# A layer of two attentions and experts: the convolution an iteration ahead, routing between attention steps, and a mask product in half arrays

## The chip, the core and the metric

The kernel runs on one core of a Trainium2 chip. Five engines work side by side, each on its own instructions in order: TensorE (PE; its weight loads are shown apart as PEld), VectorE (DVE), ScalarE (ACT), GpSimd (POOL) and SyncE (SP), which issues DMAs. They meet at semaphores. TensorE writes into PSUM, eight banks of 512 floats for each of 128 partitions. The metric is device time in microseconds for the whole kernel; lower is better.

## What is computed

64 sequences of 125 tokens with 256 features become 63 tokens each, and pass through one layer (cut from the reference):

```python
h = conv(x) + conv_b + pairs.mean()          # stride 2, kernel 2
h = layernorm(h) * gamma + beta
a = layernorm(h)                             # first attention: 16 heads, causal, with biases
h = h + softmax(mask(q @ k.T / 4)) @ v @ Wo + bo
n = layernorm(h)
d = n + rmsnorm(attention2(n)) * w_att       # second attention
dense = d + rmsnorm(silu(d @ w1) * (d @ w3) @ w2) * w_ff
probs = softmax(n @ router); top 2 of 8 experts
sparse = rmsnorm(sum(share * expert(n))) * w_moe
out = h + dense + sparse
```

## The kernel before

Tokens are padded to 64 per sequence and handled in G = 8 groups of eight sequences: a group is T = 4 tiles of 128 tokens, two sequences a tile. The order of work is written out by hand for each engine and held together by semaphores; nothing is planned at run time.

The first phase is a software pipeline. In each turn, `half(ga, gb)` does the first part of group `ga` (convolution, first norm and attention, the norm after it) woven with the second part of group `gb` = `ga - 1` (second attention, dense feed-forward, routing, the send of rows to their experts). `half(0, None)` starts it, seven turns of a loop follow (`ga` 1 to 7), and `half(None, 7)` ends it. A second phase runs 72 tiles through the experts (`beat`), and a short third sums and stores.

An attention goes by four steps j, one for each tile. TensorE: `score` (two mask products that lay the mask into two banks, then 16 products of masked keys, `kM`, and queries over row halves of the array), `turn_p` twice (turning probabilities so that keys lie along partitions, into bank 2), `weigh` twice (values, into bank 3). VectorE: `before` (the maximum and the subtraction), `after` (division, into `o`). ScalarE: `exps`, `evac` (copies turned probabilities to `pT`). POOL: `mask_keys`. Then `turn_o` turns `o`, and `project_o` is the output projection.

A turn of the loop on TensorE, before: score of step 0 and values of the second attention; convolution of `ga`, one 128-token tile after each of the first steps, into banks 4 to 7; `turn_o`, `project_o`; `turn_n` of the first norm; queries; `place_rows` (places of rows at their experts, by products with triangular matrices); keys, values; `turn(hd)`, the turned input of the feed-forward; the first score of the first attention; then the first attention's steps woven with `ups` and `down`, the eight units of the feed-forward; last `turn_n(1)`, queries and keys of the second attention and `route`.

VectorE does the convolution's bias (`conv_rows`), both norms (`statistics`, `scale`, `shift`, `normalise`), the routing (`route_top`: ranks of the eight probabilities; `take_places`), `scaled` (an rms norm, which waits for POOL's `rms_power`), `hd` and its low part, and `hidden` (one half of a gated unit, after ScalarE's gate). POOL computes the norms' reciprocal roots (`power`), the sums for y, and issues the sends. SP loads x for the next group and saves y. In the last half, `list_tiles` on VectorE lists the experts' tiles.

The mask before is one product per bank with the identity as weights and the mask, repeated for eight heads, as the 512 streamed columns:

```python
for u in range(U):
    pe.matmul(ps[:, bank + u, :], identr[:], maskr[:], start=True, stop=False, skip_group_check=True)
```

Of the kernel before, what the change touches and what calls it, by code (L numbers as in the profile page):

```python
# [40 lines left out]
LINKS_A, LINKS_B = 17, 27  # L41
# [8 lines left out]
def program(nc, x, rows, cols, ident_in, mask_in, lower_in, before_in, marks_in, own_in, conv_w, attn_w, w1_in, w3_in, w2_in,  # L50
            router_in, ew13_in, ew2_in, out):
    ctx = ExitStack()
    with ctx:
# [65 lines left out]
        identr = s1("identr", [P, P], F32R)  # L119
        maskr = s1("maskr", [P, C * R, SLOT], F32R)  # L120
        mask = s1("mask", [P, SLOT])
# [42 lines left out]
        def s2(name, shape, dt=F32):  # L164
# [37 lines left out]
        names = ("const setup fold conv order_a order_b var vare rstd n hbo nT_ps nT_a "  # L202
# [6 lines left out]
        (s_const, s_setup, s_fold, s_conv, s_order_a, s_order_b, s_var, s_vare,  # L209
         s_rstd, s_n, s_hbo, s_nT_ps, s_nT_a, s_q_ps, s_k_ps, s_q, s_k, s_km, s_v_ps, s_v0, s_v1, s_s_ps,  # L210
# [66 lines left out]

        def alone(a, g):

            return isinstance(g, int) and g == (G - 1 if a else 0)  # L280

        def score_bank(a, g, j):
            return 6 if alone(a, g) and j % 2 else 0
# [13 lines left out]
        def _(sp):  # L297
# [20 lines left out]
            sp.wait_ge(s_conv, T)  # L318
            load_x(1)
            with sp.Fori(0, G - 2) as g:  # L320
                sp.wait_ge(s_conv, g * T + 2 * T)
                load_x(g + 2)
                save_b(g)
# [7 lines left out]
            sp.wait_ge(s_rstd, G * 3)  # L331
# [58 lines left out]
        def _(pool):  # L390
# [9 lines left out]
            def power(g, k):  # L400

                pool.wait_ge(s_var, g * 3 + k + 1)
                pool.tensor_tensor(vare[:], mv[:, :, 1], epsv[:], ALU.add).then_inc(s_vare, 1)  # L403
                pool.wait_ge(s_vare, g * 3 + k + 1)
                pool.tensor_tensor(rstd[:], vare[:], nhalf[:], ALU.pow).then_inc(s_rstd, 1)
# [30 lines left out]
            def half(ga, gb):  # L436
                if gb is not None:
# [3 lines left out]
                    pool.tensor_tensor(y[:], h[:], n[1][:], ALU.add).then_inc(s_y0, 1)  # L441
                if gb is not None:
                    mask_keys(1, gb, 2)
                    mask_keys(1, gb, 3)
                if ga is not None:
                    power(ga, 0)
                    power(ga, 1)
                if gb is not None:
                    rms_power(gb, 0)
# [3 lines left out]
                if gb is not None:  # L453
                    pool.wait_ge(s_y0, gb + 1)
                    pool.wait_ge(s_rt, PRIME + gb * 2 + 1)
                    pool.tensor_tensor(y[:], y[:], rt[:], ALU.add).then_inc(s_y1, 1)
                if ga is not None:

                    pool.wait_ge(s_n, ga * (2 * T) + T)
                    pool.tensor_tensor(h0[:], h0[:], rowv[:, BO:BO + 1, :].broadcast_to([P, T, D]), ALU.add)\  # L460
                        .then_inc(s_hbo, 1)
                    mask_keys(0, ga, 2)
                    mask_keys(0, ga, 3)
                if gb is None:
# [5 lines left out]
                if gb is not None:  # L470
# [17 lines left out]

            pipeline(pool, half)
# [32 lines left out]
        def _(act):  # L522
# [9 lines left out]
            def evac(a, g, j):  # L532
                k = 4 * a + j
                for c in range(C):
                    act.wait_ge(s_pT_ps, g * 16 + 2 * k + c + 1)
# [3 lines left out]
            def evac_n(a, g):  # L539
                for c in range(C):  # L540
                    act.wait_ge(s_nT_ps, g * 4 + 2 * a + c + 1)
                    act.activation(nT[:, c, :], ps[:, c, :], ACT.Copy).then_inc(s_nT_a, 1)  # L542

            def evac_q(a, g):

                bank = 0 if a else 6
# [8 lines left out]
            def evac_v(g):  # L555
                for b in range(2):

                    act.wait_ge(s_v_ps, g * 4 + 2 + b + 1)
                    for s in range(2):
                        rows = slice(SLOT * s, SLOT * s + SLOT)  # L560
                        act.activation(v[1][rows, 2 * b:2 * b + 2, :, s, 0:HD].rearrange("p j h d -> p (j h) d"),
                                       ps[rows, 2 + b, :].rearrange("p (h d) -> p h d", d=HD), ACT.Copy)\
                            .then_inc(s_v1, 1)
# [31 lines left out]
            def half(ga, gb):  # L595
                A, Bh = ga is not None, gb is not None
                if Bh:
                    exps(1, gb, 0)
                    evac_v(gb)
                    for j in range(T):  # L600
                        evac(1, gb, j)
                        if j + 1 < T:
                            exps(1, gb, j + 1)
                    evac_o(1, gb)
                    squares(gb, 0)
                if A:
                    evac_n(0, ga)
                    if not Bh:
                        act.wait_ge(s_setup, 7)
                    evac_q(0, ga)  # L610
# [27 lines left out]
                if A:  # L638
                    evac_n(1, ga)
                if Bh:  # L640
# [5 lines left out]

            pipeline(act, half)


            attention_ended(act)  # L650

            def beat(b, four):
# [15 lines left out]
                if real(b + 1):  # L668
                    act.wait_ge(s_m_ps, b + 2)
                    if not isinstance(b, int) or b >= 1:  # L670
                        act.wait_ge(s_mup_ps, b)
                    act.activation(mT[:, 1 - r, :, :].rearrange("p c k -> p (c k)"), ps[:, 2 + 1 - r, 0:D], ACT.Copy)\
                       .then_inc(s_mT, 1)
# [39 lines left out]
        def _(pe):  # L713
# [8 lines left out]
            def turn(src, bank, done, chunks=C):  # L722
# [848 lines left out]
```

## Time and profile before

| | us |
|---|---|
| median of 3 runs (lowest, highest) | 1309.89 (1306.79, 1310.94) |
| the profiled execution | 1305.38 |
| its span, first to last instruction | 1303.5 |
| TensorE busy | 1165.7 (89%) |
| VectorE busy | 692.8 (53%) |
| ScalarE busy | 452.8 (35%) |
| POOL busy | 397.0 (30%) |
| mean granted TensorE clock | 0.948 |

A granted clock of 1.0 is 2.4 GHz and 0.5 is 1.2 GHz. Matmuls are pipelined, so a matmul's own duration is longer than the distance to the next; sums are made from groups. Waits in square brackets stand before the instruction of the row, with what ended them.

### The profile page before, as it was taken

The numbers are of one execution on the slowest core, as the hardware profiler recorded it, in microseconds if no ns is written. First come the engines' busy times: TensorE is split into PE (matmuls) and PEld (weight loads), VectorE is DVE, ScalarE is ACT, GpSimd is POOL, SyncE is SP. The second block draws the span as 40 slices with busy tenths as digits, with TensorE's granted clock in tenths as the row PEclk, the third lists the DMA queues.
The fourth block names the chain that finished last, engine by engine and source line by source line (L and its number), as shares of the span: only waits on it lengthen the run. The fifth ranks groups of instructions, "written<-read, shape, count | busy, mean of one in ns | idle before, by whom it ended". The sixth has DMA issues, their size and how long they took to land.

```text
span 1303.5 us, 23776 instructions
## 1 busy us (share of the span) xinstructions
PE 1165.7 (89%) x7760; PEld 895.4 (69%) x7761; DVE 692.8 (53%) x1646; ACT 452.8 (35%) x1011; POOL 397.0 (30%) x436
## 2 busy tenths in 40 slices
PE   3878999899989998999999899989995989999966
PEld 2556677677767776777677667767764868888842
DVE  3425734664376347535744563476445246666626
ACT  0413323332333243323332332333242445555523
POOL 1411413150315032302322150315031844444433
PEclk8979999899989998999899999989995989999988
DMA  7001000000000000001000000000031213333446
GB/s 284 1 1 33 14 21 16 32 33 0 16 32 33 0 16 32 33 0 32 16 33 16 32 16 16 16 0 33 0 157 70 70 58 117 122 120 120 129 167 235
DMA packets 38909, 70.82 MB, mean 54 GB/s; under 512 B 6173, under 2 KB 28512, under 8 KB 36960
## 3 DMA queue, kind: packets, MB, share of 16 engines
q1 hardware_dynamic: 27456, 46.19, 10.8%
q0 software_dynamic: 6672, 17.45, 3.6%
q10 hardware_dynamic: 4752, 6.82, 1.4%
q8 instruction: 16, 0.26, 0.1%
q14 instruction: 13, 0.11, 0.0%
HBM read 44.00 MB, written 27.48 MB: 55 GB/s over the span
## 4 chain that ended last, share of the span: by engine, by line
PE 75%; DVE 13%; ACT 6%; issue 4%; DMA 1%; POOL 1%; SPq 0%; POOLq 0%; DVEq 0%; ACTq 0%
PE ps L719 19%; PE ps L877 7%; PE ps L815 5%; PE ps L868 5%; PE ps L798 5%; PE ps L830 4%; PE ps L869 4%; PE ps L870 4%; PE ps L1015 3%; PE ps L1017 3%; PE ps L1016 3%; PE ps L1085 2%; PE ps L789 2%; PE ps L1040 2%; DVE scores L1155 2%
## 5 line engine op out<-in xcount | busy, mean ns | idle before, releaser
L1182 DVE SCALAR_TENSOR_TENSOR gate<-gate,ps 128x512 f32<-128x512 f32 x64 | 44.0, 688 | 182.0 <-ACT gate L576 182.0
L403 POOL TENSOR_TENSOR vare<-mv,epsv 128x4 f32<-128x4 f32 x24 | 4.8, 200 | 438.5 <-DVE mv L1134 438.5
L537 ACT ACTIVATE pT<-ps 128x512 f32<-128x512 f32 x128 | 76.5, 598 | 164.9 <-PE ps L815 164.9
L719 PE MATMUL ps<-nT,attnw 128*128 128x512 f32 x256 | 118.7, 613 | 6.8 <-ACT nT L542 6.8
L877 PE MATMUL ps<-w,hidT 128*128 128x256 f32 x512 | 124.0, 385 | 0.4 <-DVE hidT L1186 0.4
L1153 DVE TENSOR_REDUCE mx<-ps 128x16 f32<-128x1024 f32 x64 | 78.2, 1222 | 73.8 <-PE ps L798 73.6
L868 PE MATMUL ps<-hdT,w 128*128 128x512 f32 x256 | 109.7, 428 | 7.0 <-DVE hdT_low L1383 4.1
L422 POOL TENSOR_TENSOR kM<-kT,colv 128x512 f32<-128x512 f32 x64 | 66.0, 1041 | 156.9 <-DVE kT L1173 75.5
L815 PE MATMUL ps<-ident,probs 128*128 128x128 f32 x512 | 82.8, 285 | 29.8 <-ACT pT L537 12.4
L530 ACT ACTIVATE probs<-scores 128x1024 f32<-128x1024 f32 x64 | 67.7, 1057 | 119.9 <-DVE scores L1155 119.9
L877 PEld LDWEIGHTS ps<-w,hidT 128*128 128x128 f32 x512 | 94.2, 190 | 14.4 <-DVE hidT L1186 0.8
L869 PE MATMUL ps<-hdT_low,w 128*128 128x512 f32 x256 | 102.4, 400 | 0.0
L870 PE MATMUL ps<-hdT,w_low 128*128 128x512 f32 x256 | 101.8, 398 | 0.0
L830 PEld LDWEIGHTS ps<-v,pT 128*64 128x64 f32 x2048 | 71.9, 141 | 36.4 <-issue 19.9
L830 PE MATMUL ps<-v,pT 128*64 128x34 f32 x2048 | 85.2, 230 | 11.9 <-DVE o L1165 8.7
L815 PEld LDWEIGHTS ps<-ident,probs 128*128 128x128 f32 x512 | 56.2, 142 | 52.6 <-ACT probs L530 17.3
L576 ACT ACTIVATE gate<-ps 128x512 f32<-128x512 f32 x64 | 38.1, 595 | 154.0 <-PE ps L870 154.0
L719 PEld LDWEIGHTS ps<-nT,attnw 128*128 128x128 f32 x256 | 48.7, 196 | 62.1 <-issue 52.4
L506 POOL DMA_INDIRECT back<-z,target x72 | 71.6, 995 | 37.3 <-POOL zfence L505 26.3
L719 PE MATMUL ps<-attnw,oT 128*128 128x256 f32 x256 | 75.8, 462 | 5.5 <-ACT oT L568 5.5
L1155 DVE TENSOR_TENSOR scores<-ps,mx 128x1024 f32<-128x1024 f32 x64 | 78.3, 1224 | 2.8
L798 PEld LDWEIGHTS ps<-kM,qE 64*128 64x128 f32 x1024 | 62.1, 187 | 23.2 <-issue 20.3
(163 smaller groups left out, 2389.2 us busy)
## 6 DMA issues: line engine op xcount, KB each, us to landing
m<-sent SPq DMA_DIRECT2D x72, 130.0 KB, 2.1
xT<-in_x SPq DMA_DIRECT2D x32, 256.0 KB, 4.1
zg<-back SPq DMA_DIRECT2D x8, 1024.0 KB, 6.3
wu_whole<-in_ew SPq DMA_DIRECT2D x1, 4096.0 KB, 12.9
my<-y_mid SPq DMA_DIRECT2D x32, 128.0 KB, 2.3
out<-my ACTq DMA_DIRECT2D x16, 252.0 KB
y_mid<-y SPq DMA_DIRECT2D x7, 512.0 KB, 2.9
attnw<-in_attn_w ACTq DMA_DIRECT2D x1, 2048.0 KB, 11.2
```

The costliest lines, as they stand in the source:

```text
L506: pool.indirect_dma_start(out=back[:, :], in_=z[:, k, :], in_offset=None, out_offset=bass.IndirectOffsetOnAxis(ap=target[:, k:k + 1], axis=0),
L537: act.activation(pT[:, c, :], ps[:, 2, :], ACT.Copy).then_inc(s_pT_a, 1)
L719: mm = pe.matmul(dst, left(c), right(c), start=(c == 0), stop=(c == chunks - 1))
L798: mm = pe.matmul(to, qE[a][rows, c, 2 * j + s, :, :], kM[rows, j % 2, c, s, :, :], start=False, stop=True, skip_group_check=True)
L815: mm = pe.transpose(ps[:, 2, P * x:P * x + P], probs[:, C * RR * u + x, :, :], ident[:])
L830: mm = pe.matmul(ps[SLOT * e:SLOT * e + SLOT, 3, at:at + 2 * VW], pT[:, u, P * x + SLOT * e:P * x + SLOT * e + SLOT], v[a][:, j, head(c, r ...
L868: pe.matmul(to, high, hdT[:, k, :], start=(k == 0), stop=False)
L869: pe.matmul(to, high, hdT_low[:, k, :], start=False, stop=False)
L870: mm = pe.matmul(to, low, hdT[:, k, :], start=False, stop=(k == C - 1))
L877: mm = pe.matmul(ps[:, 6 + j // 2, D * (j % 2):D * (j % 2) + D], hidT[:, i % 4, P * j:P * j + P], w2[:, i, :], start=(i == 0 and j % 2 == ...
L1153: link("ab"[a], g, dve.tensor_reduce(mx[:, j % 2, :], by_head, AX, ALU.max))
L1155: dve.tensor_tensor(scores[:].rearrange("p x s k -> p (x s) k"), by_head, mx[:, j % 2, :].unsqueeze(2).broadcast_to([P, H, SLOT]), ALU.sub ...
```

## The change

1. The pipeline gets a third group, `gc` = `ga + 1`. Its convolution is done in the turn of `ga`, in banks 6 and 7 (two tiles a bank), and its two norms (`scale`, `shift`, `own_norm`) between the steps of the first attention of `ga`. Groups 0 and 1 are convolved ahead of the loop; the last turn has none.
2. On TensorE, `turn_n(0)` comes before the second attention's steps, and queries, keys and values of the first attention after its steps 0, 1 and 2. `place_rows` comes before `turn_o`, convolution tiles 0, 1 and 2 around `project_o`, the first score before `turn(hd)`, and convolution tile 3 after it. One `down` moves between the two turns of step 3 of the first attention.
3. Banks change with it: values of the second attention go to 6 and 7 instead of 2 and 3, the first norm's turn to 4 and 5, places to bank 4.
4. On VectorE, `route_top` is parted into `route_rank` and `route_share`, both after step 0 of the second attention. In the last half they stand before `after` of steps 0 and 1.
5. POOL adds the bias of the output projection into `h` early instead of into `h0`; the norms' semaphores are parted, one for each norm.
6. The mask product is parted: for each bank 64 rows of the array, with the mask as weights and the doubled identity as streamed columns.
7. At the end of the last half, the first two expert tiles are turned before the last `down`, and the last `scaled` of VectorE moves into the second beat of the experts.

```diff
         def pipeline(eng, half):
-            half(0, None)
-            with eng.Fori(0, G - 1) as g:
-                half(g + 1, g)
-            half(None, G - 1)
+            half(0, None, None)
+            with eng.Fori(0, G - 2) as g:
+                half(g + 1, g, g + 2)
+            half(G - 1, G - 2, None)
+            half(None, G - 1, None)
...
@@ POOL, half @@
+                if ga is not None:
+                    pool.wait_ge(s_n[0], ga * T + T)
+                    if gb is not None:
+                        pool.wait_ge(s_y0, gb + 1)
+                    pool.tensor_tensor(h[:], h0[:], rowv[:, BO:BO + 1, :].broadcast_to([P, T, D]), ALU.add)\
+                        .then_inc(s_hbo, 1)
...
+                if gb is not None:
+                    join_first(gb)
+                if gc is not None:
+                    power(gc, 0)
                 if ga is not None:
                     mask_keys(0, ga, 2)
                     mask_keys(0, ga, 3)
+                if gc is not None:
+                    power(gc, 1)
...
@@ ScalarE, half @@
                     for j in range(T):
                         evac(1, gb, j)
+                        if A and j == 0:
+                            evac_n(0, ga)
                         if j + 1 < T:
                             exps(1, gb, j + 1)
+                        if A and j == 1:
+                            evac_q(0, ga)
...
@@ TensorE, score @@
                 for u in range(U):
-                    pe.matmul(ps[:, bank + u, :], identr[:], maskr[:], start=True, stop=False, skip_group_check=True)
+                    rows = slice(P // U * u, P // U * (u + 1))
+                    pe.matmul(ps[:, bank + u, :], maskr[rows, :], identr[rows, :, :], start=True, stop=False,
+                              skip_group_check=True)
...
@@ TensorE, half @@
+                if A:
+                    turn_n(0, ga)
+                for j in range(T):
+                    if Bh:
+                        turn_p(1, gb, j, 0)
+                        ahead = j + 1 if A else j + 2
+                        if ahead < T:
+                            score(1, gb, ahead)
+                        elif not A and j == T - 1:
+                            place_rows(gb, range(1))
+                        turn_p(1, gb, j, 1)
+                        weigh(1, gb, j, 0)
+                        weigh(1, gb, j, 1)
+                    if A and j + 1 < T:
+                        (queries, keys, values)[j](0, ga)
+                if A and Bh:
+                    pe.wait_ge(s_k, ga * 4 + 2)
+                    place_rows(gb)
+                if not A:
+                    place_rows(gb, range(1, T))
+                if Bh:
+                    turn_o(1, gb)
+                if gc is not None:
+                    conv(gc, 0)
+                if Bh:
+                    project_o(1, gb)
+                if gc is not None:
+                    conv(gc, 1)
+                    conv(gc, 2)
...
+                if A:
+                    score(0, ga, 0)
...
+                if Bh:
+                    pe.wait_ge(s_hd, gb + 1)
+                    pe.wait_ge(s_placed, gb + 1)
+                    turn(hd, 4, s_hdT_ps)
+                if gc is not None:
+                    conv(gc, 3)
+                if Bh:
+                    ups(gb, 0)
...
+            for g in range(2):
+                for j in range(T):
+                    conv(g, j)
+            pipeline(pe, half)
...
@@ VectorE, half @@
+                    if A and Bh and j == 0:
+                        route_rank(gb)
+                        route_share(gb)
+                    if A and j == 1:
+                        evac_k(0, ga)
+                    if A and j == 2:
+                        evac_v(ga)
+                if Bh:
+                    take_places(gb)
+                if gc is not None:
+                    conv_rows(gc, 0)
...
+                if gc is not None:
+                    conv_rows(gc, 1)
+                    statistics(gc, 0, h0)
...
+                    if gc is not None and j == 0:
+                        scale(gc)
+                    elif gc is not None and j == 1:
+                        shift(gc)
+                        statistics(gc, 1, h0)
+                    elif gc is not None and j == 2:
+                        own_norm(gc)
...
@@ VectorE, beat @@
+                if isinstance(b, int) and b == 1:
+                    scaled(G - 1, 1, 6, W_FF)
```

## Rows read from the trace of the kernel before

**Rows 1.** The chain that ended last: start us, duration us, what.

```profile
...
84.41 10.67 PE ps L719 x32
...
355.88 0.44 PE ps L815 x4
356.32 0.47 PE ps L789 x2
356.78 1.09 PE ps L798 x16
...
359.81 1.93 PE ps L719 x8
...
386.92 0.87 PE ps L898 x8
387.79 7.00 PE ps L719 x24
...
951.63 8.55 PE ps L719 x32
...
```

**Rows 2.** TensorE's timeline, 341 to 429: start, us, work, idle before it.

```profile
...
341.70 0.71 PE L789 MATMUL ps<-maskr,identr 128*128 128x512 f32 x2
...
349.76 0.63 PE L815 MATMUL ps<-ident,probs 128*128 128x128 f32 x4 [0.87 <-ACT v L561]
...
370.68 1.30 PE L830 MATMUL ps<-v,pT 128*64 128x34 f32 x32 [1.24 <-DVE o L1165]
...
375.45 5.11 PE L719 MATMUL ps<-attnw,oT 128*128 128x256 f32 x16 [0.69 <-ACT oT L568]
...
397.60 0.49 PE L868 MATMUL ps<-hdT,w 128*128 128x512 f32 x1 [0.39 <-DVE hdT_low L1383]
...
401.08 0.66 PE L815 MATMUL ps<-ident,probs 128*128 128x128 f32 x4 [0.41 <-ACT probs L530]
...
428.44 0.66 PE L815 MATMUL ps<-ident,probs 128*128 128x128 f32 x4 [0.69 <-ACT pT L537]
...
```

**Rows 3.** Stretches by window: engines' busy us (instructions), granted clock, DMA share, GB/s.

```profile
...
371.50:378.30 6.80, 5.30 (x26) 4.23 (x23) 6.10 (x17) 1.20 (x2) 0.00 (x0) 0.50 0.17 60
401.08:427.15 26.07, 26.07 (x234) 20.65 (x235) 14.26 (x20) 8.99 (x13) 8.97 (x10) 1.00 0.11 41
...
```

**Rows 4.** VectorE's and POOL's timelines in the passage, 372 to 387.

```profile
...
372.65 1.37 DVE L1141 TENSOR_SCALAR h<-h,mv,rstd 128x256 f32<-128x256 f32 x4
...
376.58 1.41 DVE L1130 BATCH_NORM_STATS2 bst<-h 128x6 f32<-128x256 f32 x4
...
381.11 0.18 DVE L1253 TENSOR_REDUCE rs<-lg 128x4 f32<-128x32 f32 x1
...
381.79 1.29 POOL L412 TENSOR_TENSOR rms<-msq,nhalf 128x4 f32<-128x4 f32 x1
...
384.64 1.65 DVE L1199 SCALAR_TENSOR_TENSOR rt<-ps,rms,rowv 128x256 f32<-128x256 f32 x4
386.32 1.22 DVE L1373 TENSOR_TENSOR hd<-rt,n 128x1024 f32<-128x1024 f32 x1
```

**Rows 5.** The tile xT from 18 us on, and TensorE's timeline at the start.

```profile
...
L300 SPq DMA_DIRECT2D xT<-in_x x4: 328/432/434, 18.2 to 19.5; - x4
...
DMA to landing us min/median/max: 7.6/8.0/8.2
30.74 1.97 PE L725 MATMUL ps<-ident,n 128*128 128x128 f32 x8 [12.60 <-DVE n L1141]
...
```

**Rows 6.** TensorE's and VectorE's timelines of the last half.

```profile
...
984.35 1.11 PE L815 MATMUL ps<-ident,probs 128*128 128x128 f32 x4 [3.75 <-ACT probs L530]
...
994.94 0.19 DVE L1278 TENSOR_TENSOR place<-ps,filled 128x32 f32<-128x32 f32 x1 [5.05 <-PE ps L898]
...
1004.61 1.66 DVE L1199 SCALAR_TENSOR_TENSOR rt<-ps,rms,rowv 128x256 f32<-128x256 f32 x4
...
1055.91 0.79 PE L1015 MATMUL ps<-wu,mT 128*128 x1 [4.74 <-DVE mT_low L1460]
...
```

More of the change, by code:

```diff
@@ L276, in unit_bank, with value_bank, query_bank @@
             return 0 if isinstance(g, int) and g == G - 1 and i % 2 else 4
+        def value_bank(a, g):
+            return 2 if a and alone(a, g) else 6
+        def query_bank(a, g):
+            return 0 if a or isinstance(g, int) and g == 0 else 6
         def alone(a, g):
@@ L282, in score_bank @@
         def score_bank(a, g, j):
-            return 6 if alone(a, g) and j % 2 else 0
+            return (6 if a else 4) if alone(a, g) and j % 2 else 0
         def joined(g, j):
@@ L469, in half @@
                             .then_inc(s_split, 1)
-                if gb is not None:
+                if gb is not None and ga is not None:
                     send(gb)
@@ L534, in evac @@
                 for c in range(C):
+                    if a and j == 0 and c and not alone(a, g):
+                        evac_v(g, 1)
                     act.wait_ge(s_pT_ps, g * 16 + 2 * k + c + 1)
@@ L720, in project, with turn @@
                 return mm
-            def turn(src, bank, done, chunks=C):
-                for c in range(chunks):
+            def turn(src, bank, done):
+                for c in range(C):
                     for j in range(T):
@@ L761, in values @@
                     pe.wait_ge(s_q, g * 4 + 2)
+                    if isinstance(g, int) and g == 0:
+                        pe.wait_ge(s_var[0], 2)
+                elif not alone(a, g):
+                    pe.wait_ge(s_rt, PRIME + g * 2)
                 for j in range(T):
-                    bank = (2 if a else 6) + j // 2
+                    bank = value_bank(a, g) + j // 2
                     mm = project(ps[:, bank, D * (j % 2):D * (j % 2) + D], lambda k: nT[:, k, P * j:P * j + P],
@@ L807, in turn_p @@
                         past(pe, s_hd, g)
-                    if j == 0 and a == 1:
+                    if j == 0 and a == 1 and alone(a, g):
                         pe.wait_ge(s_v1, g * 4 + 4)
@@ L965, in half @@
                         weigh(0, ga, j, 1)
-                    if Bh:
+                    if Bh and not (A and j == T - 2):
                         down(gb, j)
@@ L1058, in beat @@
                     turn_mhid(b - 2, r)
-                if real(b + 1):
+                if real(b + 1) and not (isinstance(b, int) and b < 1):
                     turn_m(b + 1, 1 - r, (four + 1) % 4)
@@ L1345, in half @@
                     before(1, gb, 0)
-                if not Bh:
-                    dve.wait_ge(s_row, 48)
-                if A:
-                    conv_rows(ga, (0,))
+                else:
+                    for two in range(2):
+                        conv_rows(1, two)
+                    statistics(1, 0, h0)
+                    scale(1)
                 for j in range(T):
@@ L1398, in half @@
                         after(0, ga, j)
+                    if gc is not None and j == 0:
[5 more added lines that the diff above has]
+                        own_norm(gc)
+                    if not Bh and j < 3:
+                        (shift, lambda g: statistics(g, 1, h0), own_norm)[j](1)
                 if Bh:
@@ L1419, in half @@
                 assert not Bh or count["b"] == LINKS_B, count
+                assert gc is None and Bh or count["c"] == LINKS_C, count
+            dve.wait_ge(s_row, 48)
+            for two in range(2):
+                conv_rows(0, two)
+            statistics(0, 0, h0)
+            scale(0)
+            shift(0)
+            statistics(0, 1, h0)
+            own_norm(0)
             pipeline(dve, half)
@@ L1546 @@
         "ident": np.eye(P, dtype=np.float32),
-        "mask": np.where(np.arange(SLOT)[None, :] <= row, 0.0, NEG).astype(np.float32),
+        "mask": np.where(row <= np.arange(P)[None, :] % SLOT, 0.0, NEG).astype(np.float32),
         "lower": np.ascontiguousarray(np.broadcast_to(np.tril(np.ones((E, E), np.float32), -1).reshape(1, -1), (P, E * E))),
```

298 lines of the change are left out of this document (147 added, 151 removed).

## Prediction, made before the changed kernel ran

> **What bounds the kernel now.** I read the chain that ended last, then TensorE's timeline over one turn of the loop, then the other engines beside it. The chain is nearly all TensorE. One mark in it, the 32 projections that close each turn, stands at 84.41 and, seven turns on, at 951.63 [rows 1]: 867.2 us, 123.9 a turn. So the seven turns of the loop are two thirds of the 1303.5 us span, and a microsecond of a turn is worth seven.
>
> In the timeline [rows 2] TensorE stands in small waits, nearly all in the passage between the second attention of the old group and the first attention of the new one: 0.87 before the first turn of probabilities (ScalarE is still emptying the values out of banks 2 and 3), 1.24 before the last weighing (VectorE works off convolution rows first), 0.69 to 0.81 four times between the last weighing and the queries (the one at 375.45 stands for them), 0.39 before the first up-projection, 0.41 after it. With 0.69 at 428.44 they are 7 us a turn. These waits also slow the clock: from 371.5 to 378.3 the granted clock is 0.50, the 1.2 GHz level [rows 3]. The output projection at 375.45 took 5.11 us there; the same 16 x 256 columns take 3.5 at the full level [rows 1].
>
> **The loop, part by part.** The convolution of the next group but one goes into the second half of the passage; queries, keys and values of the first attention, which need only a norm finished half a turn earlier, go between the steps of the second attention. I add up TensorE's work from the mask at 341.70 to the first up-projection (397.60 now) in the new order, at full-clock durations [rows 1]:
> - score and mask 1.56 (0.47 + 1.09), twice: 3.1;
> - values 3.5, queries 3.5, keys and values 7.0, output projection 3.5 (24 products of these shapes took 7.00, half of it the 16 of 256 columns): 17.5;
> - attention steps of 3.93 (355.88 to 359.81), three, and a last without its score, estimated at 3.1: 14.9;
> - four convolution tiles of 1.93: 7.7;
> - three sets of eight turns at 0.11: 2.7 (turns of n0, of o, of hd), and placing, 1.0.
>
> Together 46.9. Waits that remain, worked out engine by engine:
> - ScalarE now does, after the first exponential, half the values, a turned tile, the other half, a turned tile and nT before the queries may start; TensorE is there about 0.5 early.
> - At the last step the second turn still waits 0.6 for pT.
> - Routing (381.11 to 384.64, 3.5 us of VectorE [rows 4]) follows the first step. The score of step 2 is not ready until the 3.5 us of queries are over, so it hides there; without the queries it would delay the next score's maximum by its 3.5.
> - hd: in the profile POOL's power ended at 383.08, 2.5 us after the output projection; the two VectorE passes then need 1.65 and 1.22 [rows 4], 5.4 in all, estimated at 5.9 with hand-overs. TensorE covers it with two convolution tiles and a score, 5.4. VectorE takes the first two convolution tiles ahead of it and waits for the second until 1.9 after the projection; its work, 512 columns at the rate of the 1024 in 1.22, ends near 2.6, a little late. Wait: 0.6.
> - The last convolution tile (1.9) covers the evacuation of turned hd (0.4 of it was seen as a wait), and the first up-projection covers subtraction and exponential, so the 0.41 goes.
>
> 46.9 + 1.8 = 48.7: the first up-projection starts at 390.4, 7.2 earlier. With the 0.41, and the 0.69 that a moved down-projection now covers, 8.3 a turn. The last turn has no convolution: 7.7 less work, but 6.6 of waits reappear (0.7 before the projection, about 4 for hd, about 2 for its low part); I give it 8.3 too. **Loop: 7 x 8.3 = -58.** Bounds: nothing if each wait returns, 10 a turn if none is left.
>
> What the loop's VectorE gets: statistics, normalising, scale and shift move into the first attention, 1.9 + 2.6 + 1.2 + 1.9 + 1.4 (1.41, 1.37 and 1.22 from [rows 4], aggregation under 0.5). A step there is 8.7 us (401.08 to 427.16, the latter being 428.44 less its wait and a turn, by three [rows 2]). VectorE was busy for 14.26 us in three such steps [rows 3], 4.8 in one, which becomes up to 7.9. Its last work of a step waits for a gate, which follows an up-projection (3.1, from 397.60 to the wait before 401.08) that itself starts some 3.4 into the step: I estimate 6.9. From there the next subtraction ends 1.3 later than now, inside 1.7 to 2.0 of slack before TensorE wants its exponential. Cost zero; without that cover up to 1.3 x 3 a turn.
>
> Added waits in other queues: POOL's power of the coming group stands before the key masks of scores 2 and 3. Statistics end near 393.8 and score 2 starts near 402.4: about 6 us to spare. The eight sends follow the second power and move some 10 us later; the norm that overwrites what they read comes 15 us after they end. SP's x load waits for a convolution finished long before, and the next is needed 35 us into a turn. No cost.
>
> **The mask.** A full-array product per bank (0.47 the pair) becomes two of 64 rows each. No row shows such a product in this type. Bounds: nothing saved if the halves run one after the other, 0.23 a pair if together. The nearest row is the score, whose halves alternate over 64 rows: 16 in 1.09 are 136 ns a pair, while one turn of the same columns over the full array takes 110. By that ratio the mask pair costs 0.30, so 0.17 saved, on 56 scores: **-9.5** (0 to -13).
> The Trainium skill (TensorEngine Tiling (Array Packing), Tiling Modes) has tiles of different rows work independently. By it alone the saving would be the full bound, -13; the score row agrees in kind, not in full.
>
> **The start.** Convolution 1 moves ahead of group 0's first turn, which started at 30.74 after 12.6 us idle [rows 5]. Its x is issued at 18.2 and lands 8.0 later, at 26.2. The four tiles need 7.7 at full clock, 15.4 at half; TensorE has been idle for 8 us, so I take 10.7, a little under midway: the turn starts at 36.9, 6 late. Projections that ran at half clock then run at full, giving back 2 to 3: +3.4. Shift (1.2) and statistics (1.9) stand before two subtractions in an attention that is short of other work: +3. **Start +6.4** (+3 to +14).
>
> **The end.** Routing stood before the last subtraction and cost TensorE 3.75 [rows 6]. Now it follows the score of step 1, where VectorE was idle: the last step starts at 980.9, not 984.35. Placing no longer waits for the evacuation of o, and the stretch stays at full clock, so the list of tiles starts near 985.3 instead of 994.94. It takes 9.67 (to 1004.61) and still stands before scaling: everything after is 9.6 earlier. Two turned expert tiles before the last down-projection, and the last scaling after them, remove the 4.74 before 1055.91; first products move to 1050.7, less the 1.7 of scaling inside the second beat, plus what half clock cost there: -6. **End -15.6.**
>
> Sum: -58 - 9.5 + 6.4 - 15.6 = -76.7. The profiled execution took 1305.4 (2 outside its span), so 1228.7; the median of runs is 4.5 above it: **1233**.
>
> **Rivals.**
> *The clock still falls in each passage* (0.23). For: every passage profiled has its half-clock stretch, and 0.5 and 0.6 us waits remain. Against: the dense run of small waits is gone. A 6.8 us stretch costs at most its half, 3.4, and 1.6 was seen on the projection; 2.4 x 7 = 17: 1250.
> *The passage's waits return elsewhere*, so that the change does not do what it says (0.08). For: hd's chain is covered to within 0.6 only, and queues are in order. Against: two projections fill each gap. Mask, start and end alone: -18.7, 1291.
> *VectorE sets the pace of the first attention* (0.05), the other side. If conversions, waits for POOL's powers and norms make the subtraction late by more than the 1.7 of slack, each of three steps in seven turns slips. To eat 76.7 it must be 76.7/21 = 3.7 beyond the slack, 5.4 late; at 6 late it is 1323. For: 7.9 of 8.7 us busy. Against: I find 1.3 late.
>
> **How the numbers follow.** My own sum has 0.64, with 1219 (no wait left, mask in full) to 1248 (mask saves nothing, start at its worst). 1218 to 1262 adds nearly all of the clock case: 0.82. A change within 0.3% (4 us) can hardly be told from none. Faster takes the first three cases but for the worst of the second rival: 0.93; within 0.3% 0.02; slower 0.05.
>
> **What would show it.** Right: turns of about 114 to 116 us; no half-clock stretch inside them; the first up-projection 48 to 49 us after the turn's first mask; two masks within 0.3 us; the list of tiles starting five or so microseconds after the last step's weighing; group 0's first turn near 37. Wrong: TensorE waiting for VectorE's subtraction or POOL's masks in the first attention; waits of over 1 us before queries or hd; a mask pair at 0.47 or more. The prediction fails first if the clock or hd's chain does.

## The result, and the profile after

The changed kernel takes 1236.3 us (median of 4 runs, 1227.7 to 1246.6), before 1310.4 beside it: a ratio of 0.942, 95% interval 0.939 to 0.945. The ratio leaves out the slowest run (1246.6); without it the median is 1234.3. I had said 1233 (1218 to 1262). Three marks of the profiled execution (1238.31 us) carry the comparison: the 32 projections that close the first half, those that close the seventh turn, and the end. (After the change six turns are in the loop; the seventh, without a convolution, is written out behind it.)

| stretch | before | after | difference | predicted |
|---|---|---|---|---|
| start, to the mark | 84.4 | 92.1 | +7.7 | +6.4 |
| seven turns | 867.2 | 805.7 | -61.5 | -67.5 (loop and mask) |
| from the last mark to the end of the span | 351.9 | 338.7 | -13.2 | -15.6 |
| sum | 1303.5 | 1236.5 | -67.0 | -76.7 |

The page of the kernel after: span, and the queue by which code is loaded (packets, MB, share).

```profile
span 1236.5 us, 23574 instructions
...
q8 instruction: 41, 0.67, 0.2%
```

The chain that ended last, kernel after, cut to the marks (start, duration, work), and what stands behind two of them:

```profile
92.09 10.79 PE ps L755 x32
...
207.41 8.55 PE ps L755 x32
215.96 2.54 issue
...
324.58 8.55 PE ps L755 x32
333.13 2.57 issue
...
443.08 8.55 PE ps L755 x32
...
556.16 8.55 PE ps L755 x32
...
897.82 8.55 PE ps L755 x32
```

Read the distances, with the two marks that are left out here (669.24 and 783.99): 115.3, 117.2, 118.5, 113.1, 113.1, 114.8, 113.8, against 123.9 before [rows 1]. The fourth and fifth are what the change can do. The two longest begin with 2.5 us in which TensorE waits for nothing that the profile shows, and which no row of before has. The windows of two turns and behind each of the two standstills (from and to; length; busy time and instructions of PE, PEld, DVE, ACT, POOL; granted clock; DMA share, GB/s) show what else they cost:

```profile
207.40:324.60 117.20, 111.52 (x820) 87.03 (x819) 65.44 (x136) 38.62 (x71) 32.58 (x31) 0.99 0.07 24
...
443.10:556.20 113.10, 109.94 (x819) 85.75 (x819) 65.43 (x136) 38.62 (x72) 32.58 (x31) 1.00 0.07 23
...
219.40:222.70 3.30, 3.30 (x18) 2.69 (x17) 1.93 (x2) 0.00 (x0) 3.30 (x3) 0.55 0.69 243
335.40:342.10 6.70, 6.40 (x28) 5.35 (x29) 2.45 (x2) 1.21 (x2) 5.66 (x3) 0.52 0.48 151
```

A turn at clock 1.00 exists now; before, the passage of each of the seven had its stretch at 0.50 (6.8 us in six of them, as in [rows 3], and 10.2 in the fourth). After each standstill the clock falls to the 1.2 GHz level for 3.3 and 6.7 us.

TensorE's timeline in a clean turn, from its first mask to its first up-projection, and the one wait behind that (a wait stands in brackets), to be held against [rows 2]:

```profile
564.64 0.50 PE L837 MATMUL ps<-identr,maskr 64*128 64x512 f32 x2
...
574.79 3.70 PE L755 MATMUL ps<-nT,attnw 128*128 128x512 f32 x8 [0.32 <-ACT nT L570]
...
594.28 0.66 PE L864 MATMUL ps<-ident,probs 128*128 128x128 f32 x4 [0.69 <-ACT pT L565]
...
598.25 1.89 PE L755 MATMUL ps<-convw,xT 128*128 128x256 f32 x8
599.98 3.62 PE L755 MATMUL ps<-attnw,oT 128*128 128x256 f32 x16
603.44 3.62 PE L755 MATMUL ps<-convw,xT 128*128 128x256 f32 x16
...
608.94 1.09 PE L761 MATMUL ps<-ident,hd 128*128 128x128 f32 x8 [0.56 <-DVE hd L1450]
...
611.67 0.49 PE L917 MATMUL ps<-hdT,w 128*128 128x512 f32 x1
...
638.69 0.66 PE L864 MATMUL ps<-ident,probs 128*128 128x128 f32 x4 [0.52 <-ACT probs L556]
```

From mask to up-projection 47.0 us (48.7 predicted, 55.9 before), with three waits of 0.32, 0.69 and 0.56 where I had worked out 0.5, 0.6 and 0.6. The 48.7 held the old mask; by my term of 0.17 for the passage's five scores, 0.9 of the 1.7 gained is the mask's. The tiles of the convolution stand around the output projection, which takes 3.62 instead of the 5.11 at half clock.

The start holds a cost that I had not seen. Three engines, kernel after:

```profile
64.86 9.10 POOL L492 TENSOR_TENSOR w_low<-w_whole,w 128x2048 fp32r<-128x2048 f32 x2
...
66.43 8.32 DVE L1201 TENSOR_SCALAR n<-h,mv,rstd 128x256 f32<-128x256 f32 x4
...
75.43 1.97 PE L888 MATMUL ps<-ident,o 128*128 128x128 f32 x8 [4.44 <-DVE o L1233]
```

The own norm of group 1 takes 8.32 us for four instructions that take 1.38 elsewhere; the division behind it is late, and TensorE waits 4.44 for it.

At the end, VectorE, then TensorE and its clock after the last weighing, and last, from the kernel before, the first up-projection there:

```profile
931.48 0.19 DVE L1351 TENSOR_TENSOR place<-ps,filled 128x32 f32<-128x32 f32 x1 [0.65 <-PE ps L955]
...
942.52 1.66 DVE L1267 SCALAR_TENSOR_TENSOR rt<-ps,rms,rowv 128x256 f32<-128x256 f32 x4 [1.29 <-POOL rms L422]
...
933.92 6.31 PE L755 MATMUL ps<-attnw,oT 128*128 128x256 f32 x16 [0.69 <-ACT oT L595]
945.49 1.97 PE L761 MATMUL ps<-ident,hd 128*128 128x128 f32 x8 [5.26 <-DVE hd L1450]
948.87 0.79 PE L917 MATMUL ps<-hdT,w 128*128 128x512 f32 x1 [1.41 <-DVE hdT_low L1456]
...
988.02 0.49 PE L1073 MATMUL ps<-wu,mT 128*128 x1
```

```profile
929.40:939.50 10.10, 9.41 (x42) 7.84 (x39) 8.26 (x23) 2.04 (x6) 0.00 (x0) 0.52 0.00 0
```

```profile
1010.97 0.80 PE L868 MATMUL ps<-hdT,w 128*128 128x512 f32 x1 [1.41 <-DVE hdT_low L1383]
```

The list of tiles starts 33.7 after the last mark, as forecast (985.3 against 951.63). But the output projection runs at half clock there and takes 6.31; POOL's power is late, and scaling waits 1.29 for it. From the first up-projection (948.87) to the first expert product 39.15 us, before 44.94 (1010.97 to 1055.91 [rows 6]).

### The profile page after: what moved, and what is told of

Same layout as the page of the kernel before. It is cut to its first block, busy times and chain, and to the rows that moved or that the text cites. A ratio compares the mean times of both kernels' runs of the same rounds, so it can differ in the third digit from the quotient of the medians.

```text
span 1236.5 us, 23574 instructions
## 1 busy us (share of the span) xinstructions
PE 1129.6 (91%) x7760; PEld 882.3 (71%) x7761; DVE 695.6 (56%) x1630; ACT 447.6 (36%) x1011; POOL 401.2 (32%) x436
## 4 chain that ended last, share of the span: by engine, by line
PE 74%; DVE 13%; ACT 6%; issue 4%; DMA 2%; POOL 1%; ACTq 0%; DVEq 0%; POOLq 0%; SPq 0%
PE ps L755 24%; PE ps L926 5%; PE ps L917 5%; PE ps L864 4%; PE ps L918 4%; PE ps L919 4%; PE ps L847 3%; PE ps L1073 3%; PE ps L1075 3%; PE ps L1074 3%; PE ps L1143 2%; PE ps L879 2%; PE ps L761 2%; PE ps L1098 2%; ACT pT L565 2%
## 5 line engine op out<-in xcount | busy, mean ns | idle before, releaser
L755 PE MATMUL ps<-nT,attnw 128*128 128x512 f32 x256 | 117.3, 607 | 3.6 <-ACT nT L570 3.6
L1218 DVE TENSOR_REDUCE mx<-ps 128x16 f32<-128x1024 f32 x64 | 78.0, 1219 | 65.7 <-PE ps L847 64.9
L755 PE MATMUL ps<-convw,xT 128*128 128x256 f32 x256 | 65.1, 410 | 15.7 <-DVE convw L1158 8.6
L420 POOL TENSOR_TENSOR msq<-ss,epsv 128x4 f32<-128x4 f32 x16 | 3.2, 201 | 208.9 <-ACT junk L619 208.9
```

Source lines behind the costliest of these rows:

```text
L755: mm = pe.matmul(dst, left(c), right(c), start=(c == 0), stop=(c == chunks - 1))
L1218: link("ab"[a], g, dve.tensor_reduce(mx[:, j % 2, :], score_rows(a, g, j), AX, ALU.max))
```

## The experiments

Four questions: what the standstills at two turns are; what each part of the change is worth; what the start's slow norm is; and whether the clock still costs where there is no convolution. Each median is of 5 or 6 runs, each ratio is to the kernel before on the same chip. Differences below are between medians. The two on the routing, the one on the end and the one on the clock ran on another chip than their base, where the kernel before ranged from 1305.9 to 1312.1; by the ratios the last-half routing, the end and the clock would come to 3.9, 5.0 and 3.3 us instead of 4.4, 4.1 and 5.1. So these three are good to 1 or 2 us.

### What stands at the head of two turns

TensorE's queue loaded 41 blocks of 16 KB after the change and 16 before. Each turn of the loop runs the same 1695 records of TensorE (1699 before), so the loop didn't grow; but it lies 59 to 63 records further on. By the packets of that queue, 9 of the 41 blocks come from 214 us on and 9 from 331 us on, at the two standstills and through the turns that follow, and none between 421 and 790. The kernel after, again:

> The changed kernel again, as the base beside which the others of this set are read: 1228 to 1246 us, 0.939 to 0.945 of before. If the standstill of TensorE at the start of the second and third turn (2.54 and 2.57 us in the first profile) comes from its code being loaded again, this profile shows the same two or a like number of turns with it and some 40 blocks in the instruction queue; the number of such turns could differ from run to run, and with it the time. Rival: the standstills are chance and are gone here, with 41 blocks or without.

Measured 1237.2 us (1229.5 to 1245.6), ratio 0.9435 (0.9411 to 0.946). Its profiled execution loaded 50 blocks, and the turns with a standstill, which are the long ones (117.3, 119.3, 117.3), were its second, fourth and fifth. So it comes back, in other turns.

```python
for _ in range(195):          # the second kernel: 256
    pe.sem_inc(s_pad, 1)
pe.wait_ge(s_ident, 16)
```

> 195 semaphore steps that nobody waits for, put in front of TensorE's first wait; nothing else. They shift the loop's code by 195 instructions. By the records the loop of before starts at record 720 and ends at 2419 (208 and 115 beyond a multiple of 256, the size of one loaded block), that of the changed kernel starts at 783 and ends at 2478 (15 and 174). If the changed kernel's code is loaded again because its end lies 59 records further in a block, so that the next block is fetched and takes the first one's place, a shift of 195 brings end and start to 113 and 210, where those of before lie: about 21 to 23 blocks in all instead of 41, no standstill at the start of turns 2 and 3, turns of 113.1 us each instead of 117.2 and 118.5 in the second and third, so 7 to 10 us less than the base, and less spread between runs. Against it stands up to 4 us at the start if the steps take longer than the wait that they stand in (8.58 us). Rival: place doesn't matter, the blocks stay at 40 and the time within 3 us of the base or above it.

> The same with 256 steps: the loop's code moves by one whole block of 256 instructions and lies in its blocks as in the base. If the place within the blocks decides, the second loading returns as in the base: some 41 blocks, standstills of 2.5 us in turns 2 and 3, and a time at the base's plus 0 to 4 us. Rival: any shift, or the steps themselves, changes the loading; then it goes with the shift of 195.

The page's code queue with 195 steps, and TensorE's timeline where the loop begins its second turn:

```profile
q8 instruction: 24, 0.39, 0.1%
```

```profile
231.51 1.85 PE L757 MATMUL ps<-router,nT 128*128 128x8 f32 x16
233.28 0.50 PE L839 MATMUL ps<-identr,maskr 64*128 64x512 f32 x2
```

The same two views with 256:

```profile
q8 instruction: 51, 0.84, 0.3%
```

```profile
240.02 1.85 PE L757 MATMUL ps<-router,nT 128*128 128x8 f32 x16
244.35 0.50 PE L839 MATMUL ps<-identr,maskr 64*128 64x512 f32 x2 [2.48 <-issue]
```

With 195 the second loading is gone, with 256, one whole block, it is back: the place of the code within the blocks decides. As whole kernels both are slower than the base, 1245.6 (1245.5 to 1246.8) and 1264.2 (1257.0 to 1267.8), because the steps cost far more than I allowed: the first product starts at 30.70 and 40.27 instead of 8.58, 0.157 us a step. Take out the later start of the loop (17.2 and 25.7 us): 1228 and 1238.5. The spread goes too: 1.3 us over five runs, against 16.1 for the base and 10.8 with 256.

The shift without its cost, by jumping over the steps:

```python
skip = pe.alloc_register("skip")
pe.reg_mov(skip, 0)
with pe.If_ne(skip, 0):
    for _ in range(192):
        pe.sem_inc(s_pad, 1)
```

> The same shift of the loop's code by 195 instructions, but jumped over instead of run: 192 semaphore steps behind a branch that is always taken, with three instructions around them. The shift that was run gave 24 blocks, no standstill, turns of 113.05 us, and cost 17.2 us at the start (first product at 30.70 us instead of 8.58, loop at 117.75 instead of 100.5). Without that cost: 1245.6 - 17.2 = 1228 us (1225 to 1232), 0.938 of before, 24 blocks, all runs within 3 us. Rival: the branch breaks the order in which the blocks come in, or the loss at the start was not the steps' own: then 40 blocks, or a loop that starts later than 103 us, and 1235 to 1245 us.

Measured 1230.0 us (1228.9 to 1230.8), ratio 0.9389 (0.9376 to 0.9402), 23 blocks, none of them between 190 and 785 us. Two of the loop's six turns as windows:

```profile
214.60:327.70 113.10, 109.94 (x819) 85.73 (x818) 65.43 (x136) 38.60 (x71) 32.56 (x32) 1.00 0.07 23
...
553.80:668.60 114.80, 111.65 (x819) 87.22 (x818) 65.42 (x136) 38.70 (x71) 32.65 (x32) 0.99 0.07 23
```

Five of six turns are within 0.1 of the first of these rows, one has a half-clock stretch of 3 us and costs 1.7 more. Mark to mark the seven turns are 796.1 us (93.09 to 889.22), 9.6 less than in the kernel after (these are the profiled executions; the medians differ by 6 to 7). This shifted kernel is the base of the experiments below.

### The mask

In the kernel before, alone:

```python
rows = slice(P // U * u, P // U * (u + 1))
pe.matmul(ps[:, bank + u, :], maskr[rows, :], identr[rows, :, :], start=True, stop=False, ...)
```

> The kernel before with one part of the change alone: the mask as a constant with 128 rows of 128 that meets an identity of row tiles, in place of the identity that meets the wide mask. My term for this part was 0.17 us for each of 56 scores in the loop and around it, -9.5 us (0.9927 of before); its bound was -13. The trace after has it at 0.22 to 0.25 less for each score, -12 to -14 us for all 56 (0.990). Rival: the scores' time is taken by the waits that follow them, and the time stays within 2 us of before.

1302.0 us (1298.9 to 1304.5), ratio 0.9951 (0.9931 to 0.997): 7.4 us, but five of the seven turns are only 0.4 to 0.6 shorter, the first and the fourth 1.8 and 1.7. The clock in the passage shows why. The first window is from the kernel with the new mask, where before the clock was at 0.50 for 6.8 us [rows 3]; the second is the fourth turn of the kernel before:

```profile
368.40:378.60 10.20, 8.70 (x52) 7.18 (x50) 6.95 (x20) 2.03 (x6) 1.54 (x3) 0.52 0.14 51
...
494.40:504.60 10.20, 8.70 (x52) 7.18 (x50) 6.92 (x20) 2.03 (x6) 1.66 (x3) 0.50 0.17 59
```

With the new mask the stretch at the lower level is half as long again, 10.2 us, in every turn but the first, which keeps 6.8; before, the fourth had 10.2 already. So where the stretch kept its length the masks gave 1.7 to 1.8 a turn (0.22 a score), and where it grew by 3.4 us it took back about 1.2 of that. Why it grew no run shows.

In the shifted kernel, the old mask back:

> The shifted kernel with the mask as before: an identity of 128 rows that meets the wide mask. My term for the mask: 0.17 us for each of 56 scores, 9.5 us slower than the shifted kernel; by the trace after (0.22 to 0.25 a score) 12 to 14 us slower. Rival: as in the kernel before, where the new mask alone gave 7.4 us (turns 0.55 us shorter instead of 1.4), the waits around the scores take part of it: 4 to 8 us.

1246.3 us (1238.5 to 1247.4), ratio 0.9496 (0.9473 to 0.952), 16.3 us slower. A clean turn, to be read against the 113.1 above:

```profile
215.80:330.00 114.20, 111.70 (x819) 86.44 (x818) 65.48 (x136) 38.63 (x71) 32.72 (x32) 1.00 0.07 23
```

TensorE works 1.8 us more (111.70 against 109.94), 0.7 of it in former waits: 1.1 a turn, 0.14 for each of its eight scores, where my term was 0.17. That makes 8 us of the 16.3. The other half I can only place: one turn of this execution took 117.5 us, at a mean clock of 0.97, and the last turn and last half have two more stretches at the lower level than the shifted kernel (6.7 us from 841.8 and 10.0 from 951.0). Both theories missed the size; the 0.14 is nearer to mine.

### The passage's cover

```python
if gc is not None:            # behind turn(hd); none around project_o
    for t in range(T):
        conv(gc, t)
```

> The shifted kernel with the four convolution tiles in one piece behind the turning of hd, where the fourth stands now, and the row additions of VectorE that take them moved with them; the convolution still runs an iteration ahead. Theory, that the tiles gain by covering the passage's waits: the waits for o, oT, the first norm and hd come back on TensorE's path with nothing in their place, 4.5 us or more for each of the six turns that have tiles, and a lower granted clock behind them as in the kernel before: 25 to 50 us slower than the shifted kernel, and turns near 119 to 121. Rival: what gained was that the convolution and its norm stand an iteration ahead, wherever its tiles stand: within 5 us.

1266.8 us (1265.4 to 1269.3), ratio 0.9673 (0.966 to 0.9686): 36.8 us slower; five of the six turns with tiles take 118.9 to 120.5, the first 121.1. TensorE's timeline:

```profile
495.72 3.72 PE L760 MATMUL ps<-attnw,oT 128*128 128x256 f32 x16 [0.74 <-ACT oT L595]
...
504.71 1.16 PE L766 MATMUL ps<-ident,hd 128*128 128x128 f32 x8 [3.94 <-DVE hd L1449]
505.66 8.73 PE L760 MATMUL ps<-convw,xT 128*128 128x256 f32 x32
```

The wait for hd grows from 0.56 to 3.94, that for oT is back with 0.74, and from 505.9 to 509.2 the clock is at its lower level (window: 0.53), 1.7 us: 3.4 + 0.7 + 1.7 = 5.8 of the 5.9 that this turn grew. The cover is shown.

### The routing

In the loop, behind the last step:

```python
if A and Bh and j == T - 1:   # was j == 0
    route_rank(gb)
    route_share(gb)
```

> The shifted kernel with the loop's routing behind the last step of the second attention, not behind its first, so that its 3.5 us of VectorE stand again between the last weighing and the passage's own work. Six turns of 113.07 with the tiles as cover; uncovered tiles cost 5.9 of the 10.4 that a turn gained, the mask 1.1, so 3.4 are not yet placed. Theory, that the routing's new place holds them: TensorE waits for the ranks at the placing, about 3 us a turn and 7 turns, 18 to 28 us slower, turns near 116. Rival: the tiles cover it too, and a turn grows by less than 1; then the rest lies in the projections that now stand between steps.

1273.2 us (1272.1 to 1275.1), ratio 0.9719 (0.9699 to 0.974): 43.2 us slower, 6.4 a turn, twice what I expected. VectorE's last rank step, then TensorE's placing:

```profile
497.85 0.18 DVE L1339 TENSOR_SCALAR chosen<-rank 128x32 f32<-128x32 f32 x1
```

```profile
498.13 0.62 PE L956 MATMUL ps<-chosen,before_t 128*128 128x40 f32 x2 [3.78 <-issue]
...
500.26 1.95 PE L893 MATMUL ps<-ident,o 128*128 128x128 f32 x8
```

The profile puts the wait of 3.78 down to nothing, but it ends 0.1 us after the ranks. The other 2.6 I place, without a run of their own, around and behind it, where the clock is at its lower level again (0.50 from 497.0 to 503.5): the turns of o take 1.95 instead of 1.07.

In the last half alone, in one piece behind step 1:

```python
if Bh and j == (0 if A else 1):
    route_rank(gb); route_share(gb)
```

> The shifted kernel (1230 us, 0.9389 of before) with the last half's routing in one piece between the second and third step, as before the change. My term: the wait of 3.75 for VectorE's subtraction returns in front of a turning of probabilities, the last step's turning comes 3.45 later, and nothing behind it takes that up: 3.4 to 5 us slower. Rival: another chain (the list of tiles behind POOL's power, or the low weights of the experts) sets the end, and it is within 1 us.

1234.4 us (1232.0 to 1235.0), ratio 0.9419 (0.9398 to 0.9441): 4.4 us slower, inside my 3.4 to 5. The wait for VectorE's subtraction is back on TensorE, through ScalarE's exponential, 4.17 where before it was 3.75 [rows 6]:

```profile
922.06 1.12 PE L869 MATMUL ps<-ident,probs 128*128 128x128 f32 x4 [4.17 <-ACT probs L556]
```

### The start's slow norm, and the end

```python
pool.wait_ge(s_n[0], 2 * T)   # own norm of group 1 done
for i in range(2):
    pool.wait_ge(s_split, 2 + i)
    pool.tensor_tensor(w13_low[:, i, :, :], ...)
    ...
```

> The shifted kernel, where GpSimd in the first half begins its two large subtractions for w13_low (9.1 us) only when VectorE has done the first own norm of group 1. Theory, that these two slow that norm (4 instructions took 8.32 us beside them and 1.38 elsewhere, and the turning of o behind it waited 4.44): the norm takes 1.4 us, the wait goes, and the time falls by 3.7 to 4.4 us. Rival: the norm is slow by itself or the wait moves on to GpSimd's power, to TensorE's keys or to the start of the loop: within 1 us.

1226.0 us (1225.1 to 1227.0), ratio 0.9357 (0.9344 to 0.937): 4.0 us faster. VectorE and TensorE:

```profile
68.13 1.37 DVE L1207 TENSOR_SCALAR n<-h,mv,rstd 128x256 f32<-128x256 f32 x4
```

```profile
73.34 1.97 PE L894 MATMUL ps<-ident,o 128*128 128x128 f32 x8 [0.82 <-DVE o L1239]
```

The norm is back at 1.37. It was GpSimd's large subtractions beside it. In the kernel after only two of the norm's four instructions were slow, 3.10 from 66.43 and 4.66 from 69.45; each ended within 0.2 us after one of GpSimd's two, and the other two took 0.40. What reads PSUM kept its time: a subtraction in the same stretch took 1.22, and beside the same two in the kernel before (50.2 to 59.3) maxima and subtractions took 1.2.
The Trainium skill (SBUF — State Buffer, Who interferes with whom) has VectorE and GpSimd share one pair of ports, held by one instruction to its end. The trace agrees: the norm's four instructions of 0.35 us each became 8.32 beside two of 4.5, and the two slow ones ended with those.

```python
pipeline(act, half)
attention_ended(act)          # evac_m, turn_m back in the beats; scaled back in the last half
```

> The shifted kernel with the first two expert tiles turned after the first phase and the last scaling in front of them, as before the change. My term: of the 4.74 us in front of the first expert product 1.7 come back elsewhere, so 3.0, and half clock gives 3 more: 3 to 6 us slower. Rival: the next wait (third product 1.5 us for the low part, TensorE's low weights) takes it: within 1 us.

1234.0 us (1232.9 to 1236.1), ratio 0.9427 (0.9406 to 0.9448): 4.1 us slower. The first row is the first expert product of this kernel, whose wait is back, the second, from the shifted one, the wait that is left there, before a later product:

```profile
984.32 0.49 PE L1072 MATMUL ps<-wu,mT 128*128 x1 [4.74 <-DVE mT_low L1554]
```

```profile
983.23 0.49 PE L1078 MATMUL ps<-wu,mT 128*128 x1 [1.48 <-DVE mT_low L1562]
```

### The clock where there is no convolution

```python
if Bh and gc is None:         # sums that nobody reads, into the free banks 6 and 7
    ...
    for j in range(1 if A else 3):
        filler(j)             # ident x w2
...                           # and half a tile before turn(hd) in the last turn, half a tile behind it in both
```

> The kernel with the shift and the later subtractions (1226 us, 0.9357 of before), in whose two halves without a convolution TensorE now multiplies an identity and w2 into the free banks 6 and 7, sums that nobody reads: one and a half tiles (3.2 us) before the turning of hd in the last turn and three (6.5 us) in the last half, where it waited 3.94 and 7.34, and half a tile behind it, where it waited 1.41. If those waits are what lets the granted clock fall (0.50 for 6.8 us from 824.6 and 13.6 us from 927.0), the stretches go and half of their length comes back: 7 to 10 us faster, 1216 to 1219 us. Rival: the stretches stay, and the products cost what they stand over, 0 to 2 us slower.

1220.9 us (1220.2 to 1224.9), ratio 0.9332 (0.9309 to 0.9355): 5.1 us faster than 1226.0, all five runs below the five of the base; but by the ratios it is 3.3 and the intervals overlap. Windows around the passages of the last turn and the last half; first with the added products, then without:

```profile
812.00:834.00 22.00, 19.34 (x133) 15.55 (x133) 11.12 (x19) 7.48 (x17) 8.62 (x8) 1.00 0.02 7
915.50:933.00 17.50, 16.03 (x67) 12.96 (x66) 13.04 (x31) 3.96 (x12) 6.77 (x9) 0.82 0.23 80
```

```profile
813.00:835.00 22.00, 15.91 (x110) 12.79 (x109) 9.70 (x19) 6.50 (x16) 6.48 (x5) 0.84 0.00 1
920.00:940.00 20.00, 10.67 (x36) 8.44 (x37) 12.52 (x24) 3.40 (x12) 12.21 (x12) 0.67 0.32 111
```

In the last turn the lower level is gone. In the last half it starts all the same, behind waits of 0.3 to 0.7 between the attention's steps, ahead of the added products, but is half as long (6.8 instead of 13.6 us). Half of 6.8 + 6.8 is 6.8; 5.1 were measured, and I had expected 7 to 10. That the stretches shrink is shown, what they give back only to 1 or 2 us. It is the fastest version here.

## Why the prediction was right, point by point

- **Loop, -58, and mask, -9.5.** Together -67.5; the shifted kernel's seven turns give 867.2 - 796.1 = -71.1, the kernel after -61.5. The mechanism was right, with 47.0 against 48.7 us for the passage. (The three waits that I worked out add up to 1.7, not 1.8.) What I had no term for is the 9.6 us, 6 to 7 by the medians, that go to loading the loop's code again: two standstills of 2.5, and the half clock behind them.
- **Mask, 0.17 a score.** As TensorE's work it was too small: 0.22 where the stretch at the lower clock kept its length. As time it was somewhat too large: 0.14 in the new order, where waits took the rest, and 0.05 to 0.08 in the turns of the kernel before whose half-clock stretch grew.
- **Moves, each priced by the waits that it hides.** Cover is worth 5.9 a turn, routing among the steps 6.4. With the mask's 1.1 the parts sum to more than a turn gained (about 10.2). Each one undone brings its own stretch at the lower clock (about 1.7 and 2.6 by the readings above), enough to account for the surplus.
- **VectorE in the first attention, cost zero.** Nearly: the clean turns' statistics and norms fit but for one wait of 0.52 on TensorE, before the last step's probabilities. It ends with ScalarE's exponential, but that had itself waited for VectorE, which worked without a break from 631.5 to 637.6 at the moved row addition, the statistics, the maximum and the subtraction. So it costs 0.5 a turn.
- **Start, +6.4: the step that failed in kind, though +7.7 is near.** Group 0's first turn starts at 35.4, earlier than the 36.9 forecast. I then allowed 3 for shift and statistics between subtractions and looked at VectorE's queue alone. GpSimd's subtractions, which I had not weighed, stretched the own norm by 7 us; moving them gave back 4.0.
- **End, -15.6.** -13.2. The routing's 3.45 measured 4.4, early expert tiles and late scaling 4.1 where I gave -6 to both and the clock together (39.15 against 44.94: -5.8). The way from the last mark to the first up-projection gave 8.3 of 9.6, because "the stretch stays at full clock" was wrong: it was at the lower level from 929.4 to 939.5 (window: 0.52).
- **The rivals.** The clock: not in the loop's passage as such, since five of the shifted kernel's six turns are at 1.00, but behind the standstills and in the two halves without convolution. Waits elsewhere: no. VectorE as the pace: only by the 0.5 above.
- **The number.** That the median lies 3 us from my 1233 is in part luck. The sum missed by 9.7 (-67.0 for -76.7); but I had added 4.5 because the median of before lay that far above its profiled execution, and this time it lay 2.0 below, which hid 6.5. Without the second loading the sum holds: the shifted kernel's span is 76.6 us shorter than before, with +8.7 at the start, -71.1 in the turns and -14.2 at the end, so that errors of 2.3, 3.6 and 1.4 cancel. (Of my range of 1219 to 1248, the ends come to 1218 and 1250 from the bounds that I gave.)

What stays open: why the code stops being loaded after two or three turns and what chooses the turns; why one turn in six of the shifted kernel still has a stretch at the lower clock; and half of the old mask's 16 us.

## What to carry to other kernels

Work that needs nothing (here a convolution an iteration ahead) is worth most where it covers a chain of small waits, because such a chain can be paid twice, once itself and once at the lower clock behind it (4.1 and 1.7 us a turn without the cover). Waits of 0.3 to 0.7 alone did not bring the clock down in the clean turns. Look at the neighbours of a moved step too: not only who is queued behind it, but which engine reads the same memory while it runs. When code is rearranged, compare the code queue's blocks as well as the waits: the same loop can be loaded once or again and again by where it begins.

## What the runs showed of the hardware

- **A loop's code is loaded again, or not, by its place in blocks of 256 instructions.** 1695 records a turn; 23 or 24 blocks in all with a shift of 195, 41 to 51 with 0 or 256. A turn that loads again begins with 2.5 us of standstill and costs 4 to 6 us, half clock included; the spread was 10.8 and 16.1 us with it and 1.3 and 1.9 without. The Trainium skill (Runtime: NRT & Kernel Launch, Instruction fetch mechanics) has code come in 16 KiB blocks of 256 instructions into a store of 2048 for TensorE, and a taken branch to a block that is not there stand still. The traces agree in the size of a block and in the standstill. It also speaks of a window of two pages; here a loop of 1695 records, over six blocks long, ran five turns in a row without loading one (none from 190 to 785 us in the shifted kernel).
- **A semaphore step of TensorE takes 0.157 us** (195 in 30.70, 256 in 40.27, both from the start of the span).
- **An instruction of VectorE can stand until one of GpSimd's ends.** Two 128 x 256 instructions of 0.35 to 0.40 us, SBUF to SBUF, took 3.10 and 4.66 beside two of 4.5 on GpSimd; held apart, all four took 1.37.
- **Time saved before a half-clock stretch can come back in it:** 1.7 to 1.8 us of mask a turn became 0.4 to 0.6 where the stretch went from 6.8 to 10.2 us.
